# Expert down projections as three products of rounded parts, with the weights split during attention, and the causal mask applied on GpSimd

## The chip, the cores and the metric

The kernel runs on one core of one Trainium2 chip. The metric is the device time of one launch in microseconds. Before the change three runs gave a median of 1179.7 us (1177.81 to 1182.18).

## The reference, cut to what matters

The input is a state-space layer, a causal self-attention and a mixture of experts with residuals. Only the last two are touched.

```python
# attention: 8 sequences of 256 rows and a class token, 16 heads of 32, one shared key and value head
scores = einsum("bqhd,bkd->bhqk", q, k) * scale
scores = where(causal, scores, finfo.min)
ctx    = einsum("bhqk,bkd->bqhd", softmax(scores), v)
h      = h + ctx @ c_proj_w.T + c_proj_b
# experts: 2056 rows of 512, top 4 of 32 experts, inner width 256, plus one shared expert
g, u = clip(x @ wg.T, -7, 7), clip(x @ wu.T, -7, 7)
y    = silu(g) * u @ wd.T                     # the down projection
h    = h + sum over the 4 experts of p * y + shared(x)
```

## The kernel before, in words

Five engines each run their own program in order and meet at semaphores. The stages follow one another: the state-space layer, attention, routing, experts.

**Attention** (`attention_stage`) is a software pipeline over the 8 sequences, written out by hand as loops over `b` from -2 to 8 on each engine. In one iteration TensorE projects the rows of sequence b+1, computes the first scores of b (for the row maxima, which VectorE takes head by head), and finishes b-1. The second scores (`key_scores`) go with a row of subtracted maxima into the banks X, ScalarE takes `Exp` of them into the tile `pt` (`probs`), and `context` multiplies `pt` with the values and with ones. Where a block of keys is the diagonal one, a second product, identity times a mask of 0 and -3e38 in bf16 (`identb`, `maskb`, line 650), is added in the same bank before `Exp`. SyncE's queue holds, in order, in each iteration: the maxima of b-1 (second half) and of b (first half) written to DRAM and read back into the stack `QS` (`place_maxima`), then the twelve copies of the queries of b+1 into `QS` (`stack_queries`). `scores(b, 0, 0)` waits for all twelve. `context(b, 0, 0)` is the last thing TensorE does in an iteration.

**Experts** (`expert_stage`) goes through 84 slots of 128 rows sorted by expert, four slots to a turn of a hardware loop of at most 24. For each slot TensorE transposes the activation of slot s (`ta`), does the second half of gate and up of slot s+1, transposes the gathered rows of s+2 (`tx`), does the down projection of s into `yb`, and the first half of gate and up of s+2. All weights are float32, and each 128x512 float32 product is two instructions. ScalarE copies the transposed activation (`actT`), takes `Silu` and scales the result; VectorE clips, copies `xT` and multiplies; GpSimd scatters the result with an accumulating DMA, waits where an expert begins until all earlier scatters have landed, and gathers rows. SyncE loads an expert's weights (1536 KB in one DMA) five slots ahead, after the scatter of an earlier slot has landed. At the head of each turn TensorE's queue reads the turn's flag and the weight buffers of the turn's first two slots from `slot_info`.

The steps of the prediction touch lines 545 to 574 (SyncE in attention), 640 to 670 and 735 to 762 (TensorE), 832 to 890 (ScalarE), 1092 to 1097 (GpSimd), 1706 to 1733 (weight loads) and 1779 to 1802 (the expert loop).

## Time and profile before

| | us |
|---|---|
| median of three runs | 1179.7 |
| the profiled execution | 1179.08 |
| its span | 1177.3 |
| state-space stage, to about | 151 |
| attention, about 151 to 471 | 320 |
| routing, about 471 to 635 | 164 |
| experts, about 635 to the end | 542 |

| engine | busy us | share of the span |
|---|---|---|
| TensorE, products | 972.9 | 83% |
| TensorE, loading of stationary tiles | 561.2 | 48% |
| VectorE | 568.6 | 48% |
| ScalarE | 374.8 | 32% |
| GpSimd | 385.0 | 33% |

The share of an engine is an average over stages that have different limits, so the table of stages has to be read with it. The time outside the span (1179.08 less 1177.3) is 1.8 us. The boundaries of the stages are read from the first and last instructions of each, to about a microsecond.

### The profile page before, as it was taken

To read this page: it belongs to the slowest core of one execution; us is meant where nothing else is said; L and a number is where in the kernel's file an instruction comes from. 1 tells how busy PE (TensorE), PEld (TensorE's weight loads), DVE (VectorE), ACT (ScalarE), POOL (GpSimd) and SP (SyncE) were. 2 spreads that over 40 slices of the span, in tenths; PEclk is the share of its full clock that TensorE was granted. 3 is DMA by queue.
4 is the path that set the end of the run, shared out by engine and by line. 5 is a ranking of instruction groups with operands and counts; after the bars stand their busy time and mean duration, and the time that the engine had idled before them with its cause. 6 is when DMAs were issued, how large, how long until landed. Compare 5 with 4: busy or idle time off the path is not lost. (4 is left out here: it accounts for less than half of the span.)

```text
span 1177.3 us, 20014 instructions
## 1 busy us (share of the span) xinstructions
PE 972.9 (83%) x4806; PEld 561.2 (48%) x4807; DVE 568.6 (48%) x1609; ACT 374.8 (32%) x857; POOL 385.0 (33%) x550
## 2 busy tenths in 40 slices
PE   0454547999999986588985999999999999999994
PEld 0354546666776652343443444444444444444442
DVE  8999925666665553659863222222222222222221
ACT  2678432445345422331031222222222222222221
POOL 1000023222233200100092355555455555455544
PEclk9867767999999988699997999999999999999998
DMA  4034413211222200200513476766876887766684
GB/s 163 0 73 93 102 42 90 52 26 39 57 57 57 55 3 2 82 1 1 224 47 129 114 204 183 191 150 145 228 217 151 241 247 196 200 145 144 153 281 73
DMA packets 59555, 137.10 MB, mean 116 GB/s; under 512 B 23488, under 2 KB 25152, under 8 KB 54736
## 3 DMA queue, kind: packets, MB, share of 16 engines
q1 hardware_dynamic: 40208, 89.36, 23.0%
q0 software_dynamic: 19296, 47.10, 20.8%
q8 instruction: 27, 0.44, 0.2%
q14 instruction: 24, 0.20, 0.1%
HBM read 176.23 MB, written 35.70 MB: 180 GB/s over the span
## 5 line engine op out<-in xcount | busy, mean ns | idle before, releaser
L1757 PE MATMUL ex_gu<-ex_wt,ex_xT 128*128 x684 | 324.4, 597 | 5.7 <-issue 4.5
L1842 DVE TENSOR_SCALAR ex_gc<-ex_gu 128x256 f32<-128x256 f32 x85 | 36.1, 424 | 376.9 <-PE ex_gu L1757 376.9
L1903 POOL DMA_INDIRECT out_dram<-ex_ys,ex_sidx x84 | 133.9, 1594 | 178.5 <-ACT ex_ys L1820 117.5
L1757 PEld LDWEIGHTS ex_gu<-ex_wt,ex_xT 128*128 128x128 f32 x684 | 124.0, 191 | 130.3 <-issue 130.2
L1798 PE MATMUL ex_y<-ex_wt,ex_actT 128*128 x336 | 158.1, 593 | 0.0
L1870 POOL DMA_INDIRECT ex_xg<-x_rows,ex_gidx x90 | 90.6, 1007 | 73.5 <-POOL ex_gidx L1867 71.4
L937 DVE CUSTOM_DVE_ANT_0 at_masked<-at_S,at_mask 128x129 f32<-128x129 f32 (+1 forms) x256 | 80.5, 352 | 67.0 <-PE at_S L623 66.5
L1820 ACT ACTIVATE ex_ys<-ex_y,ex_share 128x512 f32<-128x512 f32 x84 | 57.7, 687 | 107.7 <-PE ex_y L1798 107.7
L1814 ACT ACTIVATE ex_sil<-ex_gc 128x256 f32<-128x256 f32 x85 | 35.4, 416 | 174.6 <-DVE ex_gc L1842 174.6
L413 PE MATMUL ssm_ps<-ssm_v,ssm_q 64*64 64x64 f32 x1024 | 47.0, 274 | 47.5 <-DVEq L375 47.5
L1065 POOL TENSOR_TENSOR at_cl<-at_watt,at_ch 128x512 fp32r<-128x512 f32 x16 | 20.5, 1280 | 172.9 <-ACT at_ch L781 172.9
L1798 PEld LDWEIGHTS ex_y<-ex_wt,ex_actT 128*128 128x128 f32 x336 | 57.3, 191 | 40.1 <-issue 40.1
L623 PE MATMUL at_S<-at_KS,at_QS 96*128 96x258 f32 x256 | 65.1, 336 | 8.8 <-DVE at_nmax L937 6.7
L1828 ACT COPY ex_actT<-ex_ta 128x256 f32<-128x256 f32 x84 | 31.3, 372 | 126.8 <-PE ex_ta L1789 126.8
L413 PEld LDWEIGHTS ssm_ps<-ssm_v,ssm_q 64*64 64x64 f32 x1024 | 45.8, 184 | 49.4 <-DVEq L375 49.4
L835 ACT ACTIVATE at_pt<-at_X 128x512 f32<-128x512 f32 x96 | 52.5, 595 | 51.6 <-PE at_X L647 32.7
L1748 PEld LDWEIGHTS ex_tx<-ex_ident,ex_xg 128*128 128x128 f32 x344 | 43.2, 142 | 53.8 <-issue 53.8
L1875 POOL COPY ex_share<-ex_xg 128x1 f32 x86 | 65.7, 763 | 0.0
L1277 PE MATMUL rt_p<-rt_xT,rt_sgu 128*128 128x512 f32 (+1 forms) x160 | 61.2, 541 | 5.3 <-DVE rt_uc L1452 4.6
L1878 POOL COPY ex_sidx<-slot_rows 128x1 uint32 (+1 forms) x85 | 64.6, 760 | 0.0
L1838 DVE COPY ex_xT<-ex_tx 128x512 f32<-128x512 f32 x86 | 58.5, 680 | 6.3 <-PE ex_tx L1748 6.3
L1637 POOL TENSOR_SCALAR rt_rowsel<-rt_iota,rt_posf 128x128 bf16<-128x128 f32 x36 | 30.6, 870 | 93.8 <-DVE rt_posf L1572 93.8
(301 smaller groups left out, 1681.7 us busy)
## 6 DMA issues: line engine op xcount, KB each, us to landing
ex_wt<-in_wexp_dram SPq DMA_DIRECT2D x89, 1536.0 KB
at_QS<-at_qh SPq DMA_DIRECT2D x64, 128.0 KB, 2.4
x_rows<-rt_xa SPq DMA_DIRECT2D x16, 272.0 KB
at_QS<-at_ql SPq DMA_DIRECT2D x32, 128.0 KB, 2.4
out_dram<-H SPq DMA_DIRECT2D x16, 256.0 KB
ssm_rows<-ssm_c SPq DMA_DIRECT2D x7, 512.0 KB, 3.8
H<-ssm_rows SPq DMA_DIRECT2D x14, 256.0 KB
at_watt<-in_watt_dram SPq DMA_DIRECT2D x1, 1536.0 KB, 8.4
```

What stands on the lines that cost most here:

```text
L413: last = nc.tensor.matmul(ps[n][h, i, :], q[h, r, i].rearrange("q c a -> q (c a)"), v[h, r, i, :], start=(r == 0), stop=(r == 1))
L623: M(S[k % 2][:, 0:NK], QS[0:STACK, b % 2, p, h // 4, h % 4, :], KS[0:STACK, b % 2, :], start=True, stop=True).then_inc(s_full, 1)
L937: V.tensor_tensor_reduce(masked[:, k % 2, 0:keys], S[k % 2][:, 0:keys], mask[:, 257 - keys:257], -1.0, 3.0e38, ALU.add, ALU.min, nmax[:, p ...
L1277: last = M(gu[m][:, 0:n], sgu[:, kc, 128 * m:128 * m + 128], xT[:, kc, 128 * tiles[0]:128 * tiles[0] + n], start=(kc == 0), stop=(kc == KC ...
L1757: last = M(gu[n % 2][:], xT[n % 2][:, kc, :], wt[:, bass.ds(base + kc * 2 * FF, 2 * FF)], start=(kc == 0), stop=(kc == KC - 1))
L1798: last = M(yb[n % 2][:], actT[:, c, :], wt[:, bass.ds(base + KC * 2 * FF + c * DM, DM)], start=(c == 0), stop=(c == FC - 1))
L1820: A.activation(ys[n][:], yb[n % 2][:], ACT.Copy, scale=share[:, n:n + 1]).then_inc(y_ready, 1)
L1838: V.tensor_copy(xT[n % 2][:].rearrange("p k t -> p (k t)"), tx[:]).then_inc(tx_taken, 1)
L1870: P.indirect_dma_start(xg[n % 4][:], None, T["x2"], bass.IndirectOffsetOnAxis(ap=gidx[n % 4][:], axis=0)).then_inc(gathered[n % 4], 16)
L1875: P.tensor_copy(share[:, n % 4:n % 4 + 1], xg[n % 4][:, bass.ds(expert + DM, 1)]).then_inc(share_ready, 1)
L1878: P.tensor_copy(sidx[n % UN][:], slot_rows[:, bass.ds(slot, 1)]).then_inc(sidx_ready, 1)
L1903: P.indirect_dma_start(T["acc"], bass.IndirectOffsetOnAxis(ap=sidx[n][:], axis=0), ys[n][:], None, compute_op=ALU.add).then_inc(scattered[ ...
```

## The change

Three things are done.

In the expert loop the down projection becomes three products of parts in the format float32r, which TensorE takes in one instruction for 128x512: high activation with high weight, high with low, low with high. ScalarE writes the high part of the activation (`ah`), VectorE the rest (`al`). The weights of the down projection come as high and low parts from a DRAM tensor `down_parts`, so that each expert now has two loads of 1024 KB each instead of one of 1536 KB. The two positions of the weight buffers are kept in registers over the turns and no longer read at the head of a turn.

In attention the down weights of the 32 experts are split, four experts to an iteration, numbered 4b to 4b+3. SyncE loads 512 KB into a half of the tile `wo`, ScalarE rounds it in two copies into `dhi` (one buffer), VectorE subtracts in place, and SyncE stores 256, 256 and 512 KB and waits for all three to land before the next load. ScalarE's next rounding also waits for the stores.

The mask products are gone. GpSimd sets the probabilities of later keys to zero with a select over each 128x512 part of `pt` (`drop_later_keys`, 64 in all), `context` of a diagonal block waits for it, and `context(b, 0, 0)` is moved into the next iteration, behind the first pair of scores.

```diff
@@ SyncE, attention
+                def load_down(e):
+                    sp.dma_start(dw[:, e % 2], T["wexp"][e, :, KC * 2 * FF:]).then_inc(dw_loaded, 16)
+                def turn_down(e):
+                    sp.wait_ge(dw_low, 2 * e + 2)
+                    for k in range(2):
+                        sp.dma_start(T["dnp"][e, :, 512 * k:512 * k + 512], dhi[k].bitcast(f32)).then_inc(dw_stored, 16)
+                    sp.dma_start(T["dnp"][e, :, DW:], dw[:, e % 2]).then_inc(dw_stored, 16)
+                    if e + 2 < NEXP:
+                        sp.wait_ge(dw_stored, 48 * (e + 1))
+                        load_down(e + 2)
                 for b in range(-1, NCH + 1):
                     if b >= 1:
                         place_maxima(b - 1, 1)
                     if 0 <= b < NCH:
+                        turn_down(4 * b)
                         place_maxima(b, 0)
+                        turn_down(4 * b + 1)
                     if b + 1 < NCH:
                         stack_queries(b + 1)
+                    if 0 <= b < NCH:
+                        turn_down(4 * b + 2)
+                        turn_down(4 * b + 3)
@@ TensorE, attention
-                        last = M(X[k % 2][:], KS[...], QS[...], start=True, stop=(kc < p))
-                        if kc == p:
-                            last = M(X[k % 2][:], identb[:], maskb[:]..., start=False, stop=True)
-                        last.then_inc(x_full, 1)
+                        M(X[k % 2][:], KS[...], QS[...], start=True, stop=True).then_inc(x_full, 1)
...
+                    if kc == p:
+                        pe.wait_ge(causal, 4 * (t + 1))
@@ ScalarE, attention
+                def round_down(e):
+                    act.wait_ge(dw_loaded, 16 * (e + 1))
+                    if e:
+                        act.wait_ge(dw_stored, 48 * e)
+                    for k in range(2):
+                        A.copy(dhi[k], dw[:, e % 2, 512 * k:512 * k + 512]).then_inc(dw_high, 1)
...
                     if next_rows:
                         round_rows(b + 2, 1)
+                    if now:
+                        round_down(4 * b + 3)
                     if now:
                         probs(b, 0, 0, (2, 3))
@@ VectorE, attention
+                def rest_of_down(e):
+                    for k in range(2):
+                        dve.wait_ge(dw_high, 2 * e + k + 1)
+                        part = dw[:, e % 2, 512 * k:512 * k + 512]
+                        V.tensor_tensor(part.bitcast(fr), part, dhi[k].bitcast(f32), ALU.subtract).then_inc(dw_low, 1)
...
                         rest_of_maxima(b, 0)
                         maxima(b, 1, (2, 3))
+                        rest_of_down(4 * b + 1)
@@ GpSimd, attention
+                def drop_later_keys(b, p, js):
+                    for j in js:
+                        pool.wait_ge(exp_done, exp_index(b, p, p, j) + 1)
+                        tile = pt[:, 2 * p, j, :].rearrange("k (m q) -> k m q", m=4)
+                        P.affine_select(tile, tile, [[0, 4], [1, 128]], ALU.is_ge, 0.0, base=0, channel_multiplier=-1).then_inc(causal, 1)
@@ experts, TensorE and VectorE
-                                last = M(yb[n % 2][:], actT[:, c, :], wt[:, bass.ds(base + KC * 2 * FF + c * DM, DM)],
-                                         start=(c == 0), stop=(c == FC - 1))
+                                for a_, part in ((ah, 0), (ah, 1), (al, 0)):
+                                    last = M(yb[n % 2][:], a_[:, c, :], wd[:, bass.ds(base + (part * FC + c) * DM, DM)],
+                                             start=(c == 0 and a_ is ah and part == 0), stop=(c == FC - 1 and a_ is al))
...
+                            dve.wait_ge(ah_ready, s + 1)
+                            V.tensor_tensor(al[:].rearrange("p c t -> p (c t)"), ta[:, 0:FF],
+                                            ah[:].rearrange("p c t -> p (c t)").bitcast(f32), ALU.subtract).then_inc(ta_taken, 1)
```

The other roundings stand as follows: `round_down(4b)` behind the third projection, `round_down(4b+1)` between the last `Exp` of b-1 and `round_maxima(b, 0)`, `round_down(4b+2)` behind `round_context(b-1, 1)`. The subtractions stand behind the maxima of heads 6 and 7 (first half), 2 and 3, 8 and 9, and 14 and 15 (second half).

SyncE's queue in attention, from the maxima of sequence b (first half) to the end of the query copies of b+1, before:

```order
L553 DMA maxima_rows<-at_mT 16x2x128 [waits at_g_free0]
L556 DMA at_QS<-maxima_rows 2x2048 [waits at_stacked,at_max_stored]
L565 DMA at_QS<-at_qh 32x2x512 [waits at_qh_ready,at_x_full]
L565 DMA at_QS<-at_qh 32x2x512 x3
L565 DMA at_QS<-at_qh 32x2x512 [waits at_qh_ready]
L565 DMA at_QS<-at_qh 32x2x512 x3
L565 DMA at_QS<-at_ql 32x2x512 [waits at_ql_ready]
L565 DMA at_QS<-at_ql 32x2x512 x3
```

The same queue now, from the stores of expert 4b+1 to the first stores of 4b+2 (`down_parts` is the DRAM tensor of the parts, `at_watt` and `at_dhi` hold the high parts, `at_wo` the weights and then the low parts):

```order
L577 DMA down_parts<-at_watt 128x512 [waits at_dw_low]
L577 DMA down_parts<-at_dhi 128x512
L578 DMA down_parts<-at_wo 128x1024
L572 DMA at_wo<-in_wexp_dram 128x1024 [waits at_dw_stored]
L568 DMA at_QS<-at_qh 32x2x512 [waits at_qh_ready,at_x_full]
L568 DMA at_QS<-at_qh 32x2x512 x3
L568 DMA at_QS<-at_qh 32x2x512 [waits at_qh_ready]
L568 DMA at_QS<-at_qh 32x2x512 x3
L568 DMA at_QS<-at_ql 32x2x512 [waits at_ql_ready]
L568 DMA at_QS<-at_ql 32x2x512 x3
L577 DMA down_parts<-at_watt 128x512 [waits at_dw_low]
L577 DMA down_parts<-at_dhi 128x512
```

The query copies stand behind a wait for stores, and the stores of 4b+2 behind the query copies.

ScalarE at the end of an iteration, before:

```order
L820 COPY at_vtok<-at_G 128x64 [waits at_pv_done,at_g_full1]
L774 CAST at_xh<-at_G 128x4x128 [waits at_g_full1,at_g_full0]
L835 ACTIVATE at_pt<-at_X 128x512 [waits at_x_full,at_pv_done]
L835 ACTIVATE at_pt<-at_X 128x512 [waits at_x_full]
L774 CAST at_xh<-at_G 128x4x128 [waits at_g_full1,at_g_full0]
L835 ACTIVATE at_pt<-at_X 128x512 [waits at_x_full,at_pv_done]
L835 ACTIVATE at_pt<-at_X 128x512 [waits at_x_full]
```

and now:

```order
L840 COPY at_vtok<-at_G 128x64 [waits at_pv_done,at_g_full1]
L794 CAST at_xh<-at_G 128x4x128 [waits at_g_full1,at_g_full0]
L855 ACTIVATE at_pt<-at_X 128x512 [waits at_x_full,at_pv_done]
L855 ACTIVATE at_pt<-at_X 128x512 [waits at_x_full]
L794 CAST at_xh<-at_G 128x4x128 [waits at_g_full1,at_g_full0]
L862 CAST at_watt<-at_wo 128x512 [waits at_dw_stored,at_dw_loaded]
L862 CAST at_dhi<-at_wo 128x512
L855 ACTIVATE at_pt<-at_X 128x512 [waits at_x_full,at_pv_done]
L855 ACTIVATE at_pt<-at_X 128x512 [waits at_x_full]
```

The rounding of expert 4b+3, which waits for the stores of 4b+2, stands ahead of the last two `Exp` of the first half of sequence b.

TensorE at the head of a turn of the expert loop, before:

```order
L1694 TENSOR_LOAD slot_info
L1694 ISA x2
L1694 COMPARE_AND_BRANCH
L1752 ISA
L1752 TENSOR_LOAD slot_info
L1752 ISA x3
L1752 TENSOR_LOAD slot_info
L1752 ISA x2
L1789 MATMUL ex_ta<-ex_ident,ex_act 128x128 x2
```

and now:

```order
L1749 TENSOR_LOAD slot_info
L1749 ISA x2
L1749 COMPARE_AND_BRANCH
L1821 ISA
L1852 MATMUL ex_ta<-ex_ident,ex_act 128x128 x2
```

Two reads of `slot_info` and what belongs to them are gone from the head.

## Rows read from the trace of the kernel before

**Rows 1.** Windows of attention: length, busy us (x instructions) per engine, clock, DMA share, GB/s.

```profile
209.40:411.40 202.00, 197.68 (x1292) 141.07 (x1288) 123.63 (x516) 89.40 (x176) 55.35 (x45) 1.00 0.22 50
411.40:471.00 59.60, 45.47 (x199) 24.43 (x195) 26.32 (x94) 15.65 (x30) 4.52 (x4) 0.82 0.01 2
```

**Rows 2.** Timeline of TensorE, two slots: start, length, line, tiles, count.

```profile
807.60 1.88 PE L1798 MATMUL ex_y<-ex_wt,ex_actT 128*128 x4
809.32 1.88 PE L1757 MATMUL ex_gu<-ex_wt,ex_xT 128*128 x4
813.41 1.88 PE L1798 MATMUL ex_y<-ex_wt,ex_actT 128*128 x4
```

**Rows 3.** Timeline of TensorE over a loop head; reads of line 1752.

```profile
673.83 1.88 PE L1798 MATMUL ex_y<-ex_wt,ex_actT 128*128 x4
680.64 1.88 PE L1798 MATMUL ex_y<-ex_wt,ex_actT 128*128 x4
...
L1752 PEldq TENSOR_LOAD <-slot_info x128: 296/299/877, 642.6 to 1154.7; - x128
```

**Rows 4.** Timeline of TensorE, first and ninth float32r product of line 678.

```profile
295.05 0.40 PE L678 MATMUL at_G<-at_oh,at_ch 128*128 128x512 f32 x1
...
296.92 0.39 PE L678 MATMUL at_G<-at_oh,at_cl 128*128 128x512 f32 x1
```

**Rows 5.** Line 1903, the scatters; then a window of one loop turn.

```profile
DMA to landing us min/median/max: 4.7/4.9/9.8
...
850.18:874.38 24.20, 23.42 (x75) 11.28 (x73) 6.71 (x17) 5.90 (x12) 12.37 (x21) 1.00 0.90 283
```

**Rows 6.** Timeline of iteration b=3 of attention, all engines, from its start to its end.

```profile
277.08 0.28 PE L629 MATMUL at_G<-at_ident,at_nmax 128*16 128x128 f32 x1
...
291.71 1.08 ACT L835 ACTIVATE at_pt<-at_X 128x512 f32<-128x512 f32 x2 [0.78 <-PE at_X L650]
...
293.50 0.41 DVE L937 CUSTOM_DVE_ANT_0 at_masked<-at_S,at_mask 128x257 f32<-128x257 f32 x1
...
300.20 0.69 DVE L973 TENSOR_TENSOR at_watt<-at_watt 128x512 f32<-128x512 f32 x1
...
301.50 0.61 ACT L781 CAST at_ch<-at_watt 128x512 fp32r<-128x512 f32 x1
...
302.25 1.27 POOL L1065 TENSOR_TENSOR at_cl<-at_watt,at_ch 128x512 fp32r<-128x512 f32 x1 [0.29 <-ACT at_ch L781]
...
307.20 1.08 ACT L835 ACTIVATE at_pt<-at_X 128x512 f32<-128x512 f32 x2
...
309.15 1.06 PE L663 MATMUL at_pv<-at_pt,at_vtok 128*32 128x512 f32 x8
...
311.00 0.28 PE L629 MATMUL at_G<-at_ident,at_nmax 128*16 128x128 f32 x1
```

**Rows 7.** SyncE's queue: the twelve query copies of that iteration; then line 565 over all.

```profile
295.01 6.19 SPq L565 DMA_DIRECT2D at_QS<-at_qh  x8
301.25 2.53 SPq L565 DMA_DIRECT2D at_QS<-at_ql  x4
...
L565 SPq DMA_DIRECT2D at_QS<-at_qh x64: 588/597/1977, 172.5 to 402.8; - x64
```

**Rows 8.** DMA issues: KB each, median us from issue to landing.

```profile
ssm_rows<-ssm_c SPq DMA_DIRECT2D x7, 512.0 KB, 3.8
out_dram<-rt_w SPq DMA_DIRECT2D x1, 256.0 KB, 2.3
```

**Rows 9.** Timeline of TensorE after an idle stretch, line 602.

```profile
163.96 0.42 PE L602 MATMUL at_G<-at_xh,at_wl 128*128 128x256 f32 x1
...
167.00 0.28 PE L602 MATMUL at_G<-at_xh,at_wl 128*128 128x256 f32 x1
167.12 0.28 PE L602 MATMUL at_G<-at_xh,at_wh 128*128 128x256 f32 x1
```

**Rows 10.** The page's costliest groups: GpSimd's one-input operation on two-dimensional tiles.

```profile
L1637 POOL TENSOR_SCALAR rt_rowsel<-rt_iota,rt_posf 128x128 bf16<-128x128 f32 x36 | 30.6, 870 | 93.8 <-DVE rt_posf L1572 93.8
```

85 lines of the change are left out of this document (55 added, 30 removed).

## The prediction

> **What bounds the kernel now.** I read the windows by stage first. In the steady part of attention TensorE is busy for 197.7 of 202 us at full clock, in its last two iterations for 45.5 of 59.6 us [rows 1]. Then the timeline of TensorE in the experts: the down projection of a slot starts at 807.60, gate and up of the next at 809.32, the next down projection at 813.41, with nothing between, so a slot is 5.81 us of TensorE [rows 2]. Across a loop head the same distance is 6.81 us [rows 3]; the 84 slots have 20 such heads. TensorE bounds both stages; in attention the reader should look less at busy shares than at what each engine's queue holds in order, since this change puts new waits into four of them.
>
> **The experts.** The down projection takes 1.72 us (807.60 to 809.32) [rows 2]. Its successor is six float32r products of 128x512. Eight such products, each with a load of stationary data, take 295.05 to 296.92, that is 0.234 us each [rows 4], so six take 1.40 us and a slot saves 0.32 us; 84 slots, -27 us. VectorE's new subtraction stands between the transposed activation and the down projection, but TensorE has the second half of gate and up and four transposes to do there (over 2 us), and a 128x512 subtraction takes 0.69 us [rows 6], so a half of that is covered. The next cover is thin: the copy `xT` must be there when the down projection ends, and with 0.32 us less to cover it I allow 0 to 0.1 us a slot and take 0.
>
> The loop head costs 6.81 - 5.81 = 1.00 us [rows 3]. Two of its three reads of `slot_info` go, 0.30 us each by the row and about 0.5 us with the address work behind each. TensorE's own queue is then ready before its last products end. 20 x 1.00 = -20 us (bounds -10 and -20).
>
> An expert now brings 2048 KB instead of 1536. The first product waits for all of it: 0.52 MB more at the 283 GB/s of a full window at share 0.90 [rows 5] (315 GB/s at share 1), +1.7 us. In that window three loads and four slots fill the DMA engines to 0.90; with 4.7 MB of its 6.9 MB growing by a third it would need 24.2 x 0.90 x 8.4 / 6.9 = 27 us where four slots now take 22. Windows with three loads are rare and loads run five slots ahead, so I put 3 us on it (0 to 25). Scatters at the beginning of an expert wait for the one before to land, 4.9 us in the median, up to 9.8 [rows 5]; the last slots are one-slot experts, so the tail keeps their pace, +1 us. Sum for the experts: -27 - 20 + 1.7 + 3 + 1 = -41 us (-46 to -16).
>
> By the Trainium skill (TensorE: Matmul & The Clock Gate, section Back-to-back issue gap, and the step before it) back-to-back products of 512 columns start 216 ns apart. The row shows 234. By the page six would take 1.29 us and the experts would give 9 us more; the measured row is used.
>
> **Attention, what goes.** 64 mask products of 0.234 us. In a steady iteration there are eight, 1.9 us.
>
> **Attention, what comes.** The iteration is 33.92 us long (277.08 to 311.00) [rows 6]. I follow one chain in that iteration's own times.
> - The last two `Exp` of b-1 end at 292.79 (291.71 + 1.08) [rows 6]. In the new kernel four mask products ahead of them are gone (-0.9) and a subtraction of 1.4 us stands between maxima for which TensorE's scores wait (+0.9, an estimate: two banks cover the rest). They cancel.
> - ScalarE now rounds expert 4b+1 here, two copies of 0.61 us [rows 6]: 294.0. Behind them are the rounded maxima (0.3), VectorE's rest of them and the maxima of heads 2 and 3 (about 0.4 each, as at 293.50) [rows 6]: 295.3. Then two subtractions of 0.69 us [rows 6] and 0.3 us of handing over: 297.0.
> - SyncE issues three stores and waits until they have landed. A 512 KB store takes 3.8 us, a 256 KB store 2.3 [rows 8]; two issues of about 0.3 us stand before the large one: 4.4 us, so 301.4, and the next load is issued, 301.8.
> - Only now come the twelve query copies. They took 295.01 to 303.78, 8.8 us, in this iteration; at 0.597 us each and 0.05 between them they take 7.7 [rows 7]. I take 8.2: 310.0.
> - Stores of expert 4b+2, 4.4 us: 314.4. ScalarE has waited for them since about 307.2, where it stood ready for the last two `Exp` of the iteration [rows 6].
> - Two roundings, 1.2 us, then the two `Exp`, 1.1 us: 316.7.
> - GpSimd's two selects. The trace has no select. Its nearest row is the two-input operation on 128x512 at 1.27 us [rows 6]; a one-input operation on 128x128 at 0.87 us [rows 10] would make four times as many elements 3.5 us; from below I take a half of the nearest, 0.6. I use 1.3: the first begins when its `Exp` ends, at 316.2, the second ends at 318.8.
> - `context(b, 0, 0)` starts there. TensorE reaches it behind a projection of twelve products at 0.12 us [rows 9] and two scores, 1.8 us after line 629. The same point of the iteration before was 277.08 + 1.8 = 278.9, where the moved context of 1.85 us (309.15 to 311.00) [rows 6] now begins. Distance from one to the next: 1.85 + 318.8 - 278.9 = 41.7 us.
> - TensorE stands idle for some 6 us of it. After an idle stretch line 602 took 0.42 us a product at 163.96, and 0.28 at 167.00 [rows 9]: the lower level of the clock, 1.2 GHz, and then the upper. Three us at half speed cost 1.5 us. Iteration: 43.2 us, +9.3.
>
> Six steady iterations: +56 us. The first, without an older sequence, is on the same chain but reaches it 2 to 3 us earlier: +7. Iteration 7 has no query copies: subtractions of 4b+2 done by about 304, stores 308.4, roundings, `Exp` and selects 312.8, so 35.7 against the 33 us that it takes of the last 59.6 [rows 1]: +2.5. The tail pays two selects for four mask products: +1.5. Sum: +67 us. Bounds of an iteration: +4.7 (clock kept, copies 7.7, each set of stores 3.8, selects of 0.6) and +14.4 (copies 8.8, selects of 3.5); over seven iterations with the rest +35 and +109.
>
> Together: 1179.1 (the profiled execution, 0.6 under the median, which I leave) + 67 - 41 = 1205 us.
>
> By the Trainium skill (SBUF — State Buffer, section SBUF: two separate sides) a VectorE operation with two SBUF inputs and a GpSimd operation that reads SBUF exclude each other for a whole instruction. No row here shows the two together; what it would do to this kernel is the third rival.
>
> **Rivals.**
> - *The stores are covered.* Place: SyncE's wait ahead of the query copies and ScalarE's wait behind the stores. For it: ScalarE is busy for 89.4 of 202 us [rows 1], so it has room for the roundings, and before the change the query copies end near 304, long before the scores of the next iteration. If the stretch from 297.0 to 316.7 were 10 us shorter, the last `Exp` would not be late, and the mask products would be pure gain: -11 us over six iterations, -41 for the experts: 1127 us. Against it: each part of that stretch is a row, and the queue order is fixed. 0.15.
> - *Half the chain.* Stores of 1 MB land in 2.5 us (the 256 KB row) and the copies overlap: +4 us an iteration, +30, 1168 us. 0.10.
> - *VectorE is shut out.* GpSimd's split of the queries, 128x1024 and so about twice the 1.27 us, begins near 296 and stands beside the subtraction of 4b+1. If one blocks the other the chain grows by up to 2.4 us, seven times: 1222 us. 0.10.
> - *The select is slow*, 3.5 us: two of them add 4.4 us, seven times: 1236 us. 0.10.
> - *The DMA engines bound the experts*, the 27 us windows being common: +25, 1230 us. 0.05.
>
> **How the numbers follow.** The forecast has 0.50. A measurement of this kernel tells about 0.5% from no change, 5.9 us. Slower by more: 0.50 + 0.10 + 0.10 + 0.05 less a low tail of 0.03: 0.72. Within: 0.06. Faster: 0.22. The likeliest case alone reaches from 1168 to 1235. The range takes in the half chain and most of the slow ones: 1155 to 1238.
>
> **What would show it.** In the profile after: iterations of attention (line 652 at its full period) of about 43 us; TensorE idle ahead of the moved context, released by GpSimd's select, and a clock share below 1 in attention; ScalarE idle ahead of the fourth rounding, released by a store; the first query copy some 7 us later than before. In the experts: down projections 1.40 us long, slots of 5.49 us, loop heads without their extra 1.0 us. I would be wrong if ScalarE does not wait ahead of the fourth rounding, or if the stores land in half the time.

## The result: 82 us slower, and the experts gave nothing

The changed kernel takes 1262.4 us in the median of four runs (1253.8 to 1267.0), the kernel before 1180.2 (1177.8 to 1182.2): a ratio of 1.069 (95% interval 1.062 to 1.076). The profiled execution took 1267.0 us around a span of 1265.3. The forecast was +25 us and stopped at 1238. Its direction was right and its size was not; by stage, attention was forecast at +67 us and measured +83, the experts were forecast at -41 and measured +5.

Each stage can be cut out of the two profiles by the same instruction. "Line 652" is the transpose of the maxima at its full period, 629 before ([rows 6] show two of its starts).

| stretch | before, us | after, us | difference | forecast |
|---|---|---|---|---|
| start to line 652 of the first sequence | 209.4 | 213.1 | +3.7 | +7 (the first iteration) |
| six iterations from there | 202.0 | 265.1 | +63.1 | +56 |
| last sequence, to the wait of the last output projection | 60.3 | 76.7 | +16.4 | +4 |
| to the first down projection of the experts | 184.7 | 184.0 | -0.7 | +2 |
| first to last down projection | 502.0 | 508.4 | +6.4 | -44 |
| to the end | 18.9 | 18.0 | -0.9 | +1 |

The differences add up to the 88 us between the two spans; the profiled run of the changed kernel was one of its slower ones. The windows of the changed kernel, with busy time by engine, granted clock and share of the DMA engines, answer to [rows 1]:

```profile
core 0: us, PE busy (x) PEld busy (x) DVE busy (x) ACT busy (x) POOL busy (x), PEclk, DMA share, GB/s
213.10:478.20 265.10, 212.31 (x1240) 148.55 (x1241) 169.69 (x567) 113.48 (x224) 93.29 (x95) 0.92 0.59 180
478.20:554.90 76.70, 49.33 (x200) 25.64 (x198) 33.69 (x105) 21.35 (x42) 14.53 (x18) 0.78 0.33 112
739.00:1247.30 508.30, 474.81 (x1662) 266.95 (x1661) 175.22 (x415) 122.67 (x249) 258.25 (x413) 0.97 0.76 216
```

In the six iterations the DMA engines went from a share of 0.22 to 0.59, VectorE from 124 to 170 us, and TensorE now stands idle for 53 us of 265 and is not at full clock. In the experts TensorE was never idle for a load before; now 33.5 of 508.3 us are idle. From the page: what TensorE waits for in the experts, the select, and the stores that share SyncE's queue.

```profile
L1815 PE MATMUL ex_gu<-ex_wt,ex_xT 128*128 x684 | 341.0, 623 | 44.6 <-DMA ex_wd<-down_parts 33.0
...
L1131 POOL TENSOR_SCALAR_AFFINE_SELECT at_pt<-at_pt 128x512 f32<-128x512 f32 x64 | 43.6, 705 | 183.8 <-ACT at_pt L855 183.5
...
down_parts<-at_wo SPq DMA_DIRECT2D x32, 512.0 KB, 3.5
...
down_parts<-at_watt SPq DMA_DIRECT2D x32, 256.0 KB, 2.5
```

**One steady iteration.** The timeline of the changed kernel holds the forecast chain link by link (start, duration, engine, line; the last brackets are idle time and its releaser):

```profile
330.25 0.37 SPq L577 DMA_DIRECT2D down_parts<-at_watt  x1
...
331.12 0.45 SPq L578 DMA_DIRECT2D down_parts<-at_wo  x1
334.70 0.34 SPq L572 DMA_DIRECT2D at_wo<-in_wexp_dram  x1
...
335.14 5.11 SPq L568 DMA_DIRECT2D at_QS<-at_qh  x8
...
340.29 2.53 SPq L568 DMA_DIRECT2D at_QS<-at_ql  x4
...
342.87 0.58 SPq L577 DMA_DIRECT2D down_parts<-at_watt  x1
...
343.99 0.45 SPq L578 DMA_DIRECT2D down_parts<-at_wo  x1
349.19 0.34 SPq L572 DMA_DIRECT2D at_wo<-in_wexp_dram  x1
349.25 0.62 ACT L862 CAST at_watt<-at_wo 128x512 fp32r<-128x512 f32 x1 [4.32 <-DMA down_parts<-at_wo]
...
350.30 1.08 ACT L855 ACTIVATE at_pt<-at_X 128x512 f32<-128x512 f32 x2
...
350.95 1.32 POOL L1131 TENSOR_SCALAR_AFFINE_SELECT at_pt<-at_pt 128x512 f32<-128x512 f32 x2 [7.52 <-ACT at_pt L855]
351.11 0.68 DVE L1012 TENSOR_TENSOR H<-H,at_G 128x512 f32<-128x512 f32 x1
...
351.85 0.38 PE L652 MATMUL at_G<-at_ident,at_nmax 128*16 128x128 f32 x1 [5.44 <-DVE H L1012]
```

Stores of expert 4b+1 to the next load: 4.45 us (forecast 4.4). Query copies: 7.7 (8.2). Stores of 4b+2: 6.3 (4.4); the query copies were issued just ahead of them. Over the six iterations a set of stores behind the query copies takes 5.5 to 6.6 us, and one behind the maxima 4.3 to 4.6, but for a single 5.6. ScalarE waits 4.3 us ahead of the fourth rounding. TensorE does stop, but one link earlier than forecast: at line 652, for VectorE's sum with the output projection, which stands in VectorE's queue behind the subtraction of expert 4b+3. The period here is 45.1 us against 43.2 forecast. TensorE's longest waits over the six iterations (us in total, times, longest) are that one, the select ahead of the context, and the maxima:

```profile
PE at_G L652 <- DVE H L1012: 26.0, 5, 5.7
PE at_pv L683 <- POOL at_pt L1131: 11.1, 7, 3.6
PE at_S L646 <- DVE at_nmax L969: 10.4, 16, 1.9
```

**One expert.** Slots are 5.49 us, as forecast, and loop heads cost nothing more. But of the 83 distances between down projections 19 are longer than 5.7 us, and all together hold 52.7 us over the median slot. One of them:

```profile
794.94 0.70 PE L1862 MATMUL ex_y<-ex_wd,ex_ah 128*128 x2
...
796.19 0.40 PE L1862 MATMUL ex_y<-ex_wd,ex_al 128*128 x1
800.54 3.61 PE L1815 MATMUL ex_gu<-ex_wt,ex_xT 128*128 x4 [3.96 <-DMA ex_wd<-down_parts]
803.94 0.49 PE L1852 MATMUL ex_ta<-ex_ident,ex_act 128*128 128x128 f32 x2
804.27 1.88 PE L1815 MATMUL ex_gu<-ex_wt,ex_xT 128*128 x4
```

TensorE waits 3.96 us for the down parts, and the four products behind the wait take 3.61 us where the same four take 1.88 later, so 1.7 us more. The granted clock over these 3.61 us is 0.53, the lower of its two levels (1.2 GHz), and 1.00 behind them. Over the stage 508.3 - 474.8 = 33.5 us are idle, and TensorE is busy for 474.8 - 83 x 5.49 = 19 us more than 83 slots need; the granted clock of the stage is 0.97, where it was 1.00 before, and I put these 19 us down to it.

### The profile page after: what moved, and what is told of

It is laid out like the page before. It is cut to its first block and busy times, and to the rows that moved or that the text cites. A ratio compares the mean times of both kernels' runs of the same rounds, so it can differ in the third digit from the quotient of the medians.

```text
span 1265.3 us, 21044 instructions
## 1 busy us (share of the span) xinstructions
PE 977.6 (77%) x4910; PEld 602.0 (48%) x4911; DVE 660.3 (52%) x1757; ACT 405.5 (32%) x919; POOL 434.3 (34%) x614
## 5 line engine op out<-in xcount | busy, mean ns | idle before, releaser
L1815 PE MATMUL ex_gu<-ex_wt,ex_xT 128*128 x684 | 341.0, 623 | 44.6 <-DMA ex_wd<-down_parts 33.0
L1972 POOL DMA_INDIRECT out_dram<-ex_ys,ex_sidx x84 | 134.2, 1598 | 180.8 <-SPq L1791 77.5
L1924 DVE TENSOR_TENSOR ex_al<-ex_ta,ex_ah 128x256 fp32r<-128x256 f32 x84 | 35.7, 425 | 257.9 <-ACT ex_ah L1894 257.9
L1862 PE MATMUL ex_y<-ex_wd,ex_ah 128*128 x336 | 112.4, 415 | 0.0
L1131 POOL TENSOR_SCALAR_AFFINE_SELECT at_pt<-at_pt 128x512 f32<-128x512 f32 x64 | 43.6, 705 | 183.8 <-ACT at_pt L855 183.5
L646 PE MATMUL at_S<-at_KS,at_QS 96*128 96x258 f32 x256 | 68.6, 342 | 26.0 <-DVE at_nmax L969 22.5
L1894 ACT CAST ex_ah<-ex_ta 128x256 fp32r<-128x256 f32 x84 | 31.3, 373 | 156.5 <-PE ex_ta L1852 156.5
L646 PEld LDWEIGHTS at_S<-at_KS,at_QS 96*128 96x128 f32 x256 | 47.8, 205 | 59.6 <-DVE at_nmax L969 43.9
L1806 PEld LDWEIGHTS ex_tx<-ex_ident,ex_xg 128*128 128x128 f32 x344 | 43.2, 142 | 54.2 <-issue 54.2
L1862 PE MATMUL ex_y<-ex_wd,ex_al 128*128 x168 | 66.6, 396 | 0.0
L855 ACT ACTIVATE at_pt<-at_X 128x512 f32<-128x512 f32 x96 | 52.1, 595 | 38.8 <-PE at_X L668 38.7
```

The source lines that it names most:

```text
L646: M(S[k % 2][:, 0:NK], QS[0:STACK, b % 2, p, h // 4, h % 4, :], KS[0:STACK, b % 2, :], start=True, stop=True).then_inc(s_full, 1)
L855: A.activation(pt[:, p + kc, j, :], X[k % 2][:], ACT.Exp).then_inc(exp_done, 1)
L1815: last = M(gu[n % 2][:], xT[n % 2][:, kc, :], wt[:, bass.ds(base + kc * 2 * FF, 2 * FF)], start=(kc == 0), stop=(kc == KC - 1))
L1862: last = M(yb[n % 2][:], a_[:, c, :], wd[:, bass.ds(base + (part * FC + c) * DM, DM)], start=(c == 0 and a_ is ah and part == 0), stop=(c ...
L1972: P.indirect_dma_start(T["acc"], bass.IndirectOffsetOnAxis(ap=sidx[n][:], axis=0), ys[n][:], None, compute_op=ALU.add).then_inc(scattered[ ...
```

## Experiments

"Experts" below is the time from the first to the last down projection, "over the median" what the 83 distances hold beyond the median slot, "iteration" a sixth of the time from line 652 of the first sequence to that of the seventh (before 33.7, after 44.2), "attention" the time from there to the wait of the last output projection (before 262.3, after 341.8). Kernels given without a ratio ran once. The executions of the kernel before lie within 8 us of each other, those of the changed kernel within 13 and those of x18 within 17, so a difference of a few us between the expert stages of two profiles says nothing.

### Attention without the splits, and the experts with half the down parts

x1 edits `round_down`, `rest_of_down`, `turn_down` and `load_down` so that they run for expert 0 alone:

```
-                        turn_down(4 * b)
+                        if b == 0:
+                            turn_down(0)
...
-                                 T["dnp"][bass.ds(expert, 1), :, :].rearrange("o p n -> p (o n)"),
+                                 T["dnp"][0],
```

> The changed kernel, but attention splits only expert 0's down weights (no rounding, subtraction, load or store for the 31 others), and every expert of the last stage loads expert 0's parts: so most of the split is left out and the output is another one. Selects, moved context and the experts' three products with 2048 KB an expert stay. From the first line 652 of sequence 0 to the last output projection attention took 262.3 us before and 341.8 after. Theory A (the splits and their stores make the whole loss, the selects alone gain): 248 to 256. Theory B (selects and the moved context cost too): over 262. The experts from first to last down projection took 502.0 before and 508.4 after; they should stay at 505 to 512 here, since nothing is changed in them, unless the stores left something behind. Whole run: A 1170 to 1180, B over 1185.

Measured: 1187.9 us; attention 264.4, iteration 34.7; experts 504.7, 48.2 over the median. So the splits make 77 of the 79.5 us of attention, and the select with the moved context costs 1.0 us an iteration instead of winning the 1.9 us of its mask products. TensorE now waits at the context for the second select (7.3 us in six iterations), which takes 0.7 us a piece plus its handing over. Theory B, by a little. The experts lose the same without any store before them.

x2 changes the load of the down parts and the base of the second product:

```
-                    sp.dma_start(wd[:, bass.ds(buf * DCOLS, DCOLS)].bitcast(f32),
-                                 T["dnp"][bass.ds(expert, 1), :, :].rearrange("o p n -> p (o n)"),
+                    sp.dma_start(wd[:, bass.ds(buf * DCOLS, FC * DM)].bitcast(f32),
+                                 T["dnp"][bass.ds(expert, 1), :, 0:FC * DM].rearrange("o p n -> p (o n)"),
...
-                                    last = M(yb[n % 2][:], a_[:, c, :], wd[:, bass.ds(base + (part * FC + c) * DM, DM)],
+                                    last = M(yb[n % 2][:], a_[:, c, :], wd[:, bass.ds(base + c * DM, DM)],
```

> The changed kernel, but an expert loads only the high half of its down parts (512 KB, so 1536 KB an expert as before the change); the second product uses the high part again, so the low half of the weights is left out of the output. All else is as changed. Theory A (the bytes of the loads make the stalls of TensorE in the experts): first to last down projection 456 to 466 us (83 slots of 5.49 is 455.7; after 508.4), run about 1218. Theory B (what costs is the second load's issue, or SyncE's order behind late scatters, not the bytes): 490 us or more, run 1245 or more. Attention 342 us in both.

Measured: 1236.7 us; experts 471.7, 16.0 over the median. Against the changed kernel the bytes take 36.6 us. Between the two theories, much nearer to A: 16 us over the median stay with as many bytes as before.

### The registers alone, and with the bytes

x9 is the kernel before with `held` and the two `reg_mov` of the change, and nothing else.

> The kernel before with one part of the change alone: TensorE keeps the buffer's base in two registers over the loop head, two reads of slot_info fewer a turn. Forecast of the prediction's own term: the 20 loop heads lose their extra 1.0 us, slots stay 5.81, first to last down projection 482 us (before 502.0), run 1160 to 1163. Rival: the slots now come as fast as the loads and scatters only just allow, and stalls give part of it back, 488 to 495 us, run 1167 to 1175.

Measured: 1161.8 us (ratio 0.983, 0.980 to 0.987); experts 482.8, 0.6 over the median. The forecast's own term for the loop heads, 20 us, comes out at 19.2. TensorE is busy for all but 0.1 us of the stage:

```profile
655.50:1138.30 482.80, 482.70 (x1497) 235.76 (x1496) 139.98 (x333) 122.50 (x249) 256.82 (x410) 1.00 0.73 192
```

x16 adds 512 KB an expert that no engine reads:

```
+                    sp.dma_start(wx[:, bass.ds(buf * (FC * DM), FC * DM)],
+                                 T["wexp"][bass.ds(expert, 1), :, 0:FC * DM].rearrange("o p n -> p (o n)"),
+                                 cond=first).then_inc(w_ready[n % UN], 16)
```

> The kernel before with held registers (x9), and each expert also loads 512 KB that nobody reads, so 2048 KB as in the changed kernel; TensorE waits for them as for the rest. Slots stay 5.81 us. x9 had 482.8 us from first to last down projection, 0.6 us of it over the median slot. Theory A (bytes alone put TensorE behind the loads): 20 us of stalls or more, over 502 us, run over 1180. Theory B (bytes cost only where the slots are short, 5.49): under 10 us, under 493.

Measured: 1186.6 us; experts 503.9, 21.6 over the median, slots 5.81. The waits of TensorE in that stage:

```profile
PE ex_gu L1761 <- DMA ex_wx<-in_wexp_dram: 14.7, 10, 3.0
```

Theory A. A third more bytes undo the whole gain of the loop heads, with slots no shorter than before.

### Loads issued earlier

x10 is the changed kernel with `AHEAD = 7` and SyncE's wait moved with it (`y_full, it * UN + n + W_SEED`).

> The changed kernel with its weight loads seven slots ahead instead of five, in the same eight buffers. In the changed kernel the experts lose 52.7 us over the median slot, TensorE's releaser is mostly the load of the down parts. Theory A (the bytes: the DMA engines cannot bring 2048 KB an expert and the rows as fast as slots of 5.49 us want them): 495 to 510 us from first to last down projection, 35 us of stalls or more, and another transfer named as the releaser. Theory B (the loads are only issued late): 470 to 482 us. Attention unchanged, so the run 1250 to 1266 or 1225 to 1238.

Measured: 1268.7 us; experts 504.0, 47.5 over the median. What TensorE waits for there:

```profile
PE ex_tx L1806 <- DMA ex_xg<-x_rows,ex_gidx: 15.4, 9, 2.8
PE ex_y L1862 <- issue: 5.7, 11, 0.9
PE ex_y L1862 <- DVE ex_al L1924: 4.0, 5, 1.6
```

Theory A: no row names a weight load any more, and the stage is as long. The gathered rows (`ex_xg`) are late in their place. From a load's issue to the first product that needs it there are now about 18 us in the median, where there were 10 in the changed kernel, so it is not the late issue of the weights alone that sets the length of the stage. Nor are the DMA engines simply full: their share over the stage is 0.77.

### The split in the expert stage instead

x3 is x9 with the weights loaded as before and split in the stage itself, slot by slot:

```
+                    A.copy(dh[:], wt[:, bass.ds(buf * WCOLS + KC * 2 * FF, FC * DM)]).then_inc(dh_ready, 1)
...
+                    V.tensor_tensor(dl[:], wt[:, bass.ds(buf * WCOLS + KC * 2 * FF, FC * DM)], dh[:].bitcast(f32),
+                                    ALU.subtract).then_inc(dl_ready, 1)
...
+                                for a_, w_ in ((ah, dh), (ah, dl), (al, dh)):
```

> The kernel before, with attention untouched and the expert stage changed in another way: weights loaded as before (1536 KB), each slot's down weights split on the chip in that stage (ScalarE rounds 128x1024 after it has scaled the slot before, VectorE subtracts while it would wait for the rounded activations), then the same three products of parts, and the loop heads with held registers. Same result as the reference asks. Theory A (bytes were what the experts lost): 83 slots of 5.49 us plus few stalls, 457 to 470 us for the experts, run 1132 to 1147. Theory B (the new work of 1.0 us on ScalarE and about 1.4 us on VectorE a slot does not fit between what they wait for): slots of 5.8 us or more, 482 us or more, run 1160 to 1190.

Measured: 1160.9 us (ratio 0.982, 0.978 to 0.986); experts 486.4, 30.7 over the median, slots 5.49. Neither theory: the new work fits and the median slot is as short as promised, but 30.7 us over the median are there with the bytes of before.

x7 gives `dh` and `dl` two buffers each and changes ScalarE's order:

```
+                            round_weights(s + 1, n + 1, (it + (n + 1) // UN) * 16 + 16)
                             scale_rows(n, s)
-                            round_weights(s + 1, n + 1, (it + (n + 1) // UN) * 16 + 16)
```

> The split in the expert stage again, with two buffers each for high and low parts, so that ScalarE rounds the next slot's down weights ahead of scaling the slot before instead of behind it. The first form had 20 slots of 5.8 to 6.0 us beside those of 5.49 and lost 30.7 us over the median slot in all, most in ten slots of 6.6 to 9.9. Theory A (the small steps come from ScalarE rounding late, where its scaling waits for a scatter that has not landed): they go, 8 to 10 us less, run 1148 to 1154. Theory B (they come from elsewhere, the loads or the scatters): 1157 to 1163 again.

Measured: 1161.0 us (0.982, 0.978 to 0.985); experts 484.2, 29.3 over the median. The steps of 5.8 to 6.0 us went (16 distances instead of 31 are longer than 5.7), and the large ones took their time. Theory B.

x8 is x7 with the two edits of x10 (`AHEAD = 7`).

> The kernel of the run before (x7), and the weight loads run seven slots ahead instead of five, in the same eight buffers; the load for slot s+7 waits for the down projection of slot s-1. Theory A (the big stalls are loads that were issued too late, behind scatters that had not landed, and need only lead): stalls over the median slot fall under 12 us, run 1135 to 1145. Theory B (they are the DMA engines' own throughput in stretches of experts with one or two slots): no more than 5 us gained on x7.

Measured: 1165.4 us (0.987, 0.984 to 0.989); experts 487.5, 32.7 over the median. Theory B, and again the gathered rows are named (9.0 us) where the loads were (16.9 in x7).

x17 and x18 bring the 1536 KB by two loads; in x18 the second has semaphores of its own (`d_ready`), for which ScalarE waits, not TensorE:

```
+                    sp.dma_start(wt[:, bass.ds(buf * WCOLS + KC * 2 * FF, FC * DM)],
+                                 T["wexp"][bass.ds(expert, 1), :, KC * 2 * FF:].rearrange("o p n -> p (o n)"),
+                                 cond=first).then_inc(w_ready[n % UN], 16)
```

> The split in the expert stage (x7) with each expert's 1536 KB brought by two loads, 1024 and 512 KB, instead of one, with the same waits. Slots are 5.49 us. With one load the stage lost 29.3 us over the median slot, while the changed kernel with half the down parts, which also brings 1536 KB but by two loads, lost 16.0. Theory A (the form of the load makes that difference): 14 to 20 us over the median, run 1145 to 1153. Theory B (it is made elsewhere, by the two engines' new work or by where scatters and loads happen to meet): 26 to 33 us, run 1157 to 1163.

> As x17, and gate and up of a slot wait for the first load alone; the second is waited for by ScalarE's rounding, which comes later. Theory A (stalls are loads that land late, so every later wait gains): 5 to 12 us less than x17 over the median, run 1138 to 1150. Theory B (gathers and scatters hold the stage at the same pace): within 4 us of x17.

Measured: 1172.1 us (0.994, 0.990 to 0.997) and 1173.8 (0.994, 0.988 to 1.000); experts 488.0 and 493.6, 33.2 and 38.7 over the median. No gain in either, which is theory B's side, though x18 lies 5.5 us above x17 where B said within 4, and both ran longer than B said. Neither the form of the load nor the place of its wait is what makes the stalls of short slots. Why x2, with the same bytes and slots, loses only 16 us stays open.

The expert stages side by side (over the median, us):

| slot | 1536 KB an expert | 2048 KB an expert |
|---|---|---|
| 5.81 us | 0.6 (x9) | 21.6 (x16) |
| 5.49 us | 16.0 (x2), 29 to 39 (x3, x7, x8, x17, x18) | 41 to 53 (after, x1, x10 and the kernels below) |

At 5.81 us the bytes alone cost 21 us. At 5.49 us they cost 37 between the changed kernel and x2, which differ in the bytes alone, but only 2 to 23 against the five kernels whose ScalarE and VectorE also split the weights in the stage. So that the bytes cost is shown; how much at 5.49 us rests on one execution of x2.

### Attention: waits, engines, bytes

x4 takes the waits for stores just issued out of SyncE's and ScalarE's queues:

```
                     sp.wait_ge(dw_low, 2 * e + 2)
+                    if 1 <= e < NEXP - 1:
+                        sp.wait_ge(dw_stored, 48 * e)
+                        load_down(e + 1)
...
-                        act.wait_ge(dw_stored, 48 * e)
+                        act.wait_ge(dw_low, 2 * e)
```

> The changed kernel, but in attention nobody waits for a store to land right after it was issued: SyncE loads the next expert's weights ahead of the stores instead of behind them, and the stores take both halves from the tile of low parts, so that ScalarE may round the next expert as soon as VectorE has subtracted (the high part is left out of what is stored; as many bytes and stores as before). All roundings, subtractions, loads, stores and query copies stay in their places. Theory A (the chain of stores that land, then query copies, then stores, sets the iteration): steady iterations of line 652 fall from 44.5 us to 33 to 37, attention from 342 to 265 to 295 us. Theory B (the instructions themselves on ScalarE, VectorE and SyncE, or the DMA traffic, make the loss): over 41 us an iteration, over 320 us. Experts unchanged at about 508.

Measured: 1237.9 us; iteration 41.7, attention 324.4; experts 496.9. Theory B. The waits taken out are worth 17 us of the 79 in attention. They are not all: a load still waits for the stores of the expert before. SyncE's waits for stores over the six iterations, changed kernel and then x4:

```profile
SPq L572 <- DMA down_parts<-at_wo: 84.2, 24, 4.8
```

```profile
SPq L577 <- DMA down_parts<-at_wo: 32.4, 6, 6.7
```

x5 keeps the engines' work and drops the transfers; `load_down` is called for experts 0 and 1 alone, `turn_down` for expert 0:

```
-                    act.wait_ge(dw_loaded, 16 * (e + 1))
+                    act.wait_ge(dw_loaded, 32)
...
-                        act.wait_ge(dw_stored, 48 * e)
+                        act.wait_ge(dw_low, 2 * e)
```

> The changed kernel with all 32 splits of ScalarE and VectorE in their places in attention, but with the loads and stores of expert 0 alone: SyncE moves nothing for the others, ScalarE waits for VectorE instead of for a store, and every expert of the last stage loads expert 0's parts (so the weights of 31 experts are left out of the output). Without any split attention's steady iteration was 34.5 us, with all of it 44.5, and 41.5 when nobody waited for a store just issued. Theory A (the queue chain is the smaller part, the 5.5 us of subtractions an iteration on VectorE and 4.9 on ScalarE, in the middle of work that TensorE waits for, are the larger): 38 to 41 us here. Theory B (the transfers, 6 MB an iteration beside the query copies, are the larger part): 34.5 to 36.5 us. Run: A 1215 to 1240, B 1188 to 1200.

Measured: 1224.1 us; iteration 40.1, attention 300.5. Theory A: with next to no store on the way, 6.4 us of the 10.5 an iteration are there (1.0 of them is x1's).

x15 drops VectorE's subtractions from that (`rest_of_down` is called for expert 0 alone):

> The kernel with the engines' work alone (x5), without VectorE's subtractions but for expert 0: ScalarE makes all 64 roundings (the weights of 31 experts are left out of the output). With both the steady iteration is 40 us, with neither 34.5. Theory A (VectorE's 5.5 us stand in the chain that TensorE waits for at lines 646 and 652): 34.5 to 36 us here. Theory B (ScalarE's 4.9 us in front of Exp and of what it takes from PSUM are the larger half): 37.5 us or more.

Measured: 1177.4 us; iteration 34.8, attention 265.6. Theory A: ScalarE's 64 roundings cost nothing, and VectorE's subtractions, with ScalarE's waits for them, cost 5.3 us an iteration, about their own length (eight of 0.69). What TensorE waits for from 251 to 400 us, x5 and then x15:

```profile
PE at_G L647 <- DVE H L1009: 8.9, 4, 2.2
PE at_S L641 <- DVE at_nmax L966: 5.4, 10, 1.2
```

```profile
PE at_pv L678 <- POOL at_pt L1127: 4.9, 4, 1.2
PE at_G L609 <- ACT at_pcls L842: 3.9, 4, 1.0
PE at_G L647 <- DVE H L1010: 3.1, 4, 0.8
```

With the subtractions TensorE waits 14.3 us of this stretch for VectorE, at the maxima and at the sum with the output projection; without them 3.1.

x6 is the other half. `turn_down` becomes `carry`, with the same loads and stores, and waits for the load instead of for VectorE:

```
+                    sp.wait_ge(dw_loaded, 16 * (e + 1))
+                    for k in range(2):
+                        sp.dma_start(T["dn2"][e, :, 512 * k:512 * k + 512], dw[:, e % 2, 512 * k:512 * k + 512]).then_inc(dw_stored, 16)
+                    sp.dma_start(T["dn2"][e, :, DW:], dw[:, e % 2]).then_inc(dw_stored, 16)
+                    if e + 2 < NEXP:
+                        sp.wait_ge(dw_stored, 48 * (e + 1))
+                        load_down(e + 2)
```

> The changed kernel with the transfers alone: SyncE loads every expert's down weights and stores them (as many stores and bytes, at the same places of its queue, waiting for the load and then for the stores), but nothing is rounded or subtracted but for expert 0, and the last stage loads expert 0's parts for all (the weights of 31 experts are left out of the output). Theory A (engine work is the larger part): steady iterations 35 to 38 us, since the query copies still stand behind two sets of stores but nothing else waits for a store. Theory B (transfers and SyncE's queue): 40 to 42 us. Run: A 1190 to 1210, B 1225 to 1245.

Measured: 1268.4 us; iteration 45.6, attention 344.7: as slow as the whole change, although no engine does any of it. Beyond either theory, on B's side.

x11 is x6 with `load_down(e + 1)` ahead of the stores of e, as in x4:

> The kernel with the transfers alone again (x6: loads and stores of all experts, no rounding or subtraction but for expert 0, the last stage fed with expert 0's parts for all, so the weights of 31 experts are left out of the output), but SyncE no longer waits for stores just issued: the next load stands ahead of the stores instead of behind their landing. With the wait the steady iteration was 44.5 us or more, although no engine had any of the work. Theory A (SyncE's queue is full of waits one behind another: four sets of stores, two placements of maxima and twelve query copies an iteration): 34.5 to 38 us. Theory B (the DMA engines' throughput): 42 us or more.

Measured: 1236.1 us; iteration 41.0, attention 319.7. Nearer to B: the waits taken out are worth 4.6 us an iteration, and 6.3 us over x1 remain.

x13 is x6 with its waits, but from expert 2 on each load and store moves an eighth of its bytes (`512 * k:512 * k + 64` and so on):

> The transfers alone once more (x6: every load and store at its place in SyncE's queue, with both waits, no rounding or subtraction but for expert 0, the last stage fed with expert 0's parts for all), but every load and store from expert 2 on moves an eighth of its bytes; so the weights of 31 experts are left out of the output. With all bytes the steady iteration was 44.5 to 46.8 us with the waits and 41.9 without. Theory A (bytes: what the stores put on the DMA engines delays their own landing and that of the maxima and queries behind them): 35 to 38 us, since four landings of about 2 us are left. Theory B (the number of transfers and of waits, each with its fixed time, fills SyncE's queue whatever it moves): 40 us or more.

Measured: 1183.5 us; iteration 34.6, attention 269.0. Theory A: as many transfers and waits in the same queue cost the iteration nothing once they are small. (Attention as a whole is 4.6 us longer than in x1, in and behind the last sequence.) SyncE's queue in that kernel, from one set of stores to the next load and on to the query copies:

```profile
334.28 0.26 SPq L559 DMA_DIRECT2D at_QS<-maxima_rows  x1
334.89 0.81 SPq L578 DMA_DIRECT2D down_copy<-at_wo  x2
335.75 0.43 SPq L579 DMA_DIRECT2D down_copy<-at_wo  x1
337.47 0.33 SPq L573 DMA_DIRECT2D at_wo<-in_wexp_dram  x1
337.91 5.09 SPq L568 DMA_DIRECT2D at_QS<-at_qh  x8
```

A set of three stores holds the queue for 2.6 us (334.89 to 337.47) where the one of the changed kernel holds it for 4.45 and, behind the query copies, 6.3. By the Trainium skill (SBUF — State Buffer, section The DMA setup-cost knee) a transfer pays about 2 us that do not depend on its bytes, and beyond that its bytes at 436 GB/s. Its estimate for a set would be 2.3 us with an eighth of 1 MB and 4.4 with all of it; the set of 2.6 us and that of 4.45 agree with it within 0.3 us, the 6.3 us behind the query copies do not.

x14 is the changed kernel with all its work and waits, and an eighth of the bytes:

> The changed kernel with all its roundings, subtractions, loads, stores and waits in attention, but loads and stores from expert 2 on move an eighth of their bytes, and the last stage loads expert 0's parts for all (the weights of 31 experts are left out of the output). The engines' work alone made iterations of 40 us, the whole change 44.5. Theory A (bytes make the difference above the engines' work): 39 to 41 us. Theory B (the chain of store, query copies, store, ScalarE holds with short landings too): 42.5 us or more.

Measured: 1225.0 us; iteration 40.2, attention 305.7. Theory A: what is left is the engines' work, to 0.1 us the iteration of x5.

x12 moves the fourth split behind the last `Exp` on ScalarE and behind the sum on VectorE:

```
                     if now:
-                        round_down(4 * b + 3)
-                    if now:
                         probs(b, 0, 0, (2, 3))
+                        round_down(4 * b + 3)
```

> The changed kernel, all work kept, with the fourth split of an iteration moved by one place on two engines: ScalarE rounds expert 4b+3 behind the iteration's last two Exp, VectorE subtracts it behind the sum with the output projection. Same result as the reference asks. In the changed kernel TensorE waits 5 to 6 us an iteration at line 652 for that sum, which stands behind the subtraction. Theory A (this place is what lets the store of 4b+2 reach TensorE): steady iterations 37 to 41 us, run 1225 to 1245. Theory B (the queue of SyncE goes round in its own time, and TensorE only waits elsewhere): 43.5 to 45.5 us, run 1258 to 1268.

Measured: 1276.2 us; iteration 46.2, attention 355.4. Theory B, and 2 us an iteration worse: TensorE's wait at line 652 names a place, not the cause.

| iteration, us | kernel |
|---|---|
| 33.7 | before |
| 34.7 | x1: select and moved context, no splits |
| 34.8 | x15: and ScalarE's roundings |
| 34.6 | x13: x1 and all transfers, an eighth of their bytes |
| 40.1, 40.2 | x5, x14: all engine work, without the bytes |
| 41.0 | x11: bytes, no engine work, no waits for stores just issued |
| 41.7 | x4: everything but the waits for stores just issued |
| 44.2 | after |
| 45.6 | x6: bytes and waits, no engine work |

The two halves do not add up, as either is enough to make the iteration long: over x1 the engines' work alone costs 5.4 us, the transfers alone 10.9, both together 9.5. Why the transfers alone cost more than the whole change is not shown.

## Why the prediction was off

**Experts: the failed step.** The term "I put 3 us on it (0 to 25)" for 2048 KB instead of 1536 measured 37 us (after against x2), and 25 to 37 if x2 is set against each of the eleven kernels that load 2048 KB into slots of 5.49 us (496.9 to 508.4 us for the experts); with slots of 5.81 us it is 21 (x16 against x9). The prediction had the number that decides, 27 us of the DMA engines' time where four slots take 22. It called such windows rare and trusted the lead of five slots. Neither holds in the trace of the kernel before. The window of [rows 5], at 0.90, is not the densest, and 10 of the 80 windows of four slots are above 0.85. The four slots from 940.4 us have a share of 0.95, and these three slots, in which TensorE waits for no transfer, one of 1.01:

```profile
692.30:710.70 18.40, 17.64 (x57) 8.44 (x56) 5.01 (x13) 4.43 (x9) 9.31 (x15) 1.00 1.01 341
```

And a load does not leave five slots ahead. SyncE's queue issues it some 3 to 4 us after an earlier slot's scatter has landed, so from its issue to the first product that needs it there were about 15 us in the median before, and 10 in the changed kernel. Take the weights of slot 21 in both. Before, the scatter ahead of them landed in 4.8 us, and the load left 13.5 us ahead of the need. Now the scatter took 8.8 us, the load left 7 us ahead, and TensorE waited:

```profile
758.89 0.35 SPq L1711 DMA_DIRECT2D ex_wt<-in_wexp_dram  x1
```

```profile
845.88 0.35 SPq L1766 DMA_DIRECT2D ex_wt<-in_wexp_dram  x1
...
858.42 3.77 PE L1815 MATMUL ex_gu<-ex_wt,ex_xT 128*128 x4 [5.25 <-DMA ex_wd<-down_parts]
```

```profile
842.00:845.00 3.00, 3.00 (x9) 1.52 (x10) 0.42 (x1) 0.37 (x1) 1.91 (x3) 1.00 0.02 7
847.00:858.40 11.40, 6.17 (x23) 3.37 (x22) 2.69 (x7) 2.16 (x4) 6.32 (x11) 0.87 0.98 296
```

The DMA engines are idle just before this load (share 0.02) and full while TensorE waits for it (0.98). GpSimd's queue shows the same: ahead of its scatters it waited 117.5 us for the slots' results and 42.8 for landings before the change, 34.4 and 77.5 now. So the bytes seem to act in two ways, by filling the dense windows and by making landings late on which other transfers wait. No run separates the two: with 18 us from issue to need (x8, x10) the weights are on time, and the gathered rows, whose queue has the same waits, are late instead.

The same step missed that the gain was itself a load: four slots in 22 us instead of 24.2 ask for gathers, scatters and weights faster. That cost 16 us at the least (x2) of the 27 that the short down projections gave. And the range of the experts' sum was too narrow by its own terms: its bounds (0.1 us a slot for the copy, -10 for the loop heads, 25 for the loads) add up to -1 us, not to -16.

**Experts: the right steps.** Slot 5.49 us: measured 5.49. Loop heads -20: measured -19.2, alone (x9). The rival "the DMA engines bound the experts" came nearest to what happened, at a price of 25 us where about 50 were due, and 0.05 of the chance.

**Attention: a cover put at nothing.** Of the four pairs of subtractions in an iteration the prediction priced one at 0.9 us ("They cancel") and had one as a link of its chain; the other two it left out. Alone they cost 5.3 us an iteration (x5 against x15). VectorE was busy for 124 of 202 us [rows 1], which looks like room, but its maxima and sums stand in the chain that TensorE waits for at lines 646 and 652, and what is set among them delays that chain by about its own length.

**Attention: the chain.** Its links on SyncE, ScalarE and GpSimd were there, and 43.2 us an iteration was near the 44.2 measured. That it came so near is partly luck: stores behind the query copies took 1.1 to 2.2 us more than the 4.4 taken, two selects 1.3 less than taken, and TensorE stopped first for a sum on VectorE that was not in the chain. What the chain did not say is what lay under it: without the stores 40.1 us remain (x5), so the rival "the stores are covered", 1127 us, could not have come true. The transfers' part is also not a matter of their number and of waits in a full queue but of bytes (x13). The query copies and the maxima share the DMA engines with 1 MB of stores: one of the two stores of the maxima in an iteration holds the queue for 3.2 to 3.8 us from its issue, where before the change all but two of the twelve took 1.4 to 1.5, and in x13 it is 1.4 to 2.9.

**The last sequence.** "Iteration 7 has no query copies" gave +2.5; it measured +13.5. The queue of SyncE was behind TensorE by then, and most of the delay came due at the moved context, the place that the forecast had named for the steady iterations:

```profile
483.43 0.62 ACT L862 CAST at_watt<-at_wo 128x512 fp32r<-128x512 f32 x1 [9.66 <-DMA down_parts<-at_wo]
...
485.13 1.32 POOL L1131 TENSOR_SCALAR_AFFINE_SELECT at_pt<-at_pt 128x512 f32<-128x512 f32 x2 [10.33 <-ACT at_pt L855]
...
486.60 1.94 PE L683 MATMUL at_pv<-at_pt,at_vtok 128*32 128x512 f32 x8 [6.31 <-POOL at_pt L1131]
```

**The select.** Taken at 1.3 us, measured 0.705. Both the rival that it is slow and the forecast were too high; even so, it does not beat the mask products (x1).

**VectorE shut out by GpSimd.** It happens. GpSimd subtracts from 338.91 to 340.18, and VectorE's subtraction that begins meanwhile takes 1.41 us instead of 0.68:

```profile
338.91 1.27 POOL L1107 TENSOR_TENSOR at_cl<-at_watt,at_ch 128x512 fp32r<-128x512 f32 x1 [0.47 <-ACT at_ch L801]
...
339.32 1.41 DVE L1018 TENSOR_TENSOR at_wo<-at_wo,at_watt 128x512 fp32r<-128x512 f32 x1 [0.63 <-ACT at_watt L862]
...
340.66 0.68 DVE L1018 TENSOR_TENSOR at_wo<-at_wo,at_dhi 128x512 fp32r<-128x512 f32 x1
```

Over the six iterations the first subtraction of a pair takes 867 ns in the mean and the second 680, and GpSimd's split of the queries 2981 ns where it took 2397 before (2970 in x5, 2399 in x15, which lacks the subtractions). By the Trainium skill (SBUF — State Buffer, section SBUF: two separate sides) an operation of VectorE with two inputs in SBUF and one of GpSimd that reads it exclude each other for a whole instruction, whoever comes first; the trace agrees, in both directions. Its price on VectorE, 24 x 0.19 = 4.5 us in six iterations, is small beside the rest; what GpSimd's 0.6 us an iteration cost is not shown.

## What to carry to other kernels

Before shortening the work of the engine that bounds a stage, look for the densest window of its DMA engines, and ask what they must do when that window gets shorter: here a stage at 0.71 of their time in the mean, and at 1.01 over its densest three slots, had room for 20 us of shorter loop heads and not for a third more bytes. Measure a load's lead in the trace, from its issue to its first use, and not in the slots that the program names. An instruction set into an engine's queue is free only if nobody waits for what stands behind it, whatever the engine's busy share. And price a chain together with what would be left if it were gone. The cheapest part of this change, two registers kept over a loop head, is faster than both kernels by itself (1161.8 us, x9).

## What the runs showed of the hardware

- A stall of TensorE costs more than its length: the four products behind a wait of 3.96 us took 3.61 us instead of 1.88, at a granted clock of 0.53, and over the expert stage 33.5 us of waiting came with 19 us more of busy time.
- A transfer's landing depends on its neighbours about as much as on its size: the set of stores of 1 MB at 330.25 us let the next load go 3.1 us after its last issue had ended, the one behind the query copies 4.75 us after; with an eighth of the bytes (x13, from 334.89 us) it was 1.3 us in both places.
- The same scatter, of slot 15, landed in 4.8 us before the change and in 8.8 us after it.
- GpSimd's affine select of 128x512 takes 0.705 us, less than its two-input operation on the same shape (1.27).
